# A mixture of experts on one core: result rows stored in table order and gathered by GpSimd, tokens sorted in two sets

## The diff under test

Blocks of results are now stored by plain transfers in the order of the block table. GpSimd gathers them back, one tile and one choice at a time, once the last block of a set is stored; the weights are applied on VectorE after the gather (`combine`), in the tokens' layout. The seven sorted batches form two sets, of three and four batches, each with its own region, counts, block table and result array: 13 and 16 groups. The first set's table is computed in the last attention step. The dense batch comes after both sets, under the second gather. Fourteen scatters instead of eleven are issued in each attention step, the rows carry no number and no weights, and four input buffers replace three. In the first set's groups VectorE also computes the second table and the eighth batch's routing. The core of the diff:

```diff
-NG = -(-(2 * TOKS + E * (BLK - 1)) // (BLK * GRP))
-NBLK = NG * GRP
-MOST = -(-TOKS // BLK)
-SPARE = NBLK - 2 * TOKS // BLK + 1
-CAP, YCAP = TOKS + BLK, TOKS + (E + SPARE) * BLK
-LOADS, STORES = 3, 4
-PP, PJ = 98, 53
-PARTS = (0, 14, 27, 40, 53)
-EACH = 11
+PHASES = ((0, 3), (3, NS))
+NG = tuple(-(-(2 * (hi - lo) * NW + E * (BLK - 1)) // (BLK * GRP)) for lo, hi in PHASES)
+G0 = (0, NG[0], NG[0] + NG[1])
+MOST = max(-(-(hi - lo) * NW // BLK) for lo, hi in PHASES)
+SPARE = max(n * GRP - 2 * (hi - lo) * NW // BLK for n, (lo, hi) in zip(NG, PHASES)) + 1
+CAP = max(hi - lo for lo, hi in PHASES) * NW + BLK
+REGION = E * CAP + SPARE * BLK
+LOADS, STORES = 4, 4
+EACH = 2 * NT
...
+        def fill(f):
+            sp.wait_ge(total_ready, f + 1)
+            for e in range(0, E, 4):
+                _, ends = nc.values_load_multi_w_load_instructions(
+                    total_i[0:1, f, e:e + 4], engines=[mybir.EngineType.SP], min_val=0,
+                    max_val=f * REGION + E * CAP - BLK,
+                    skip_runtime_bounds_check_because="an expert has fewer rows in a region than its CAP")
+                for j in range(4):
+                    sp.dma_start(x_d[bass.ds(ends[j], BLK), :], pad[:]).then_inc(pads_stored[f], 16)
...
+        def store_y(g, f):
+            sp.wait_ge(y_ready, g + 1)
+            n = g - G0[f]
+            sp.dma_start(y_d[f][n * GRP * BLK:(n + 1) * GRP * BLK, :].rearrange("(j p) c -> p j c", p=BLK),
+                         yb[g % STORES][:]).then_inc(y_stored[g % STORES], 16)
+        fill(0)
+        sp.wait_ge(h2_ready, NB)
+        store_rows(NB - 1, h2_d, h2_stored)
+        for f, (lo, hi) in enumerate(PHASES):
+            sp.wait_ge(table_ready, f + 1)
+            sp.wait_ge(x_scattered[f], (hi - lo) * NT * 2 * 16)
+            sp.wait_ge(pads_stored[f], (E + 1) * 16)
+            for g in range(G0[f], G0[f + 1]):
+                load_rows(g, f)
+                if g >= G0[f] + 5:
+                    store_y(g - 5, f)
+                if g == 8:
+                    fill(1)
+            for g in range(G0[f + 1] - 5, G0[f + 1]):
+                store_y(g, f)
...
+        def store_out(b):
+            sp.wait_ge(fin_done, b + 1)
+            store_rows(b, out[b], out_stored)
+        for b in range(NS):
+            store_out(b)
...
         def scatter_x(n):
             b, k, t = n // (2 * NT), n // NT % 2, n % NT
             if n % (2 * NT) == 0:
-                pool.wait_ge(rw_ready, b + 1)
                 pool.wait_ge(slots_ready, b + 1)
             rows = tile_n(t)
             nc.gpsimd.indirect_dma_start(x_d, bass.IndirectOffsetOnAxis(ap=slot_i[0:rows, b, k, t:t + 1], axis=0),
-                                         xrow[0:rows, b, t, :], None).then_inc(x_scattered, 16)
+                                         xrow[0:rows, b, t, :], None).then_inc(x_scattered[b >= PHASES[1][0]], 16)
...
-        for g in range(NG):
-            pool.wait_ge(y_ready, g + 1)
-            for j in range(GRP):
-                nc.gpsimd.indirect_dma_start(
-                    y_d, bass.IndirectOffsetOnAxis(ap=goes_to[g % STORES][:, j:j + 1], axis=0),
-                    yb[g % STORES][:, j, :], None).then_inc(y_stored[g % STORES], 16)
+        def gather_y(b):
+            if b >= 4:
+                pool.wait_ge(fin_done, b - 3)
+            for k in range(2):
+                for t in range(NT):
+                    rows = tile_n(t)
+                    nc.gpsimd.indirect_dma_start(
+                        yg[b % 4][0:rows, k, t, :], None, y_d[b >= PHASES[1][0]],
+                        bass.IndirectOffsetOnAxis(ap=y_i[0:rows, b, k, t:t + 1], axis=0)).then_inc(y_loaded[b], 16)
+        pool.wait_ge(yg_ready, 1)
+        for f, (lo, hi) in enumerate(PHASES):
+            pool.wait_ge(yi_ready, f + 1)
+            for k in range(STORES):
+                pool.wait_ge(y_stored[k], len(range(k, G0[f + 1], STORES)) * 16)
+            for b in range(lo, hi):
+                gather_y(b)
...
+        for f in range(2):
+            first, end = G0[f], G0[f + 1]
+            x_high(first)
+            for g in range(first, end + 1):
+                if g == 7:
+                    dispatch_weights(NB - 1)
+                if g + 1 < end:
+                    x_high(g + 1)
+                if g > first:
+                    prod_out(g - 1)
+                if g < end:
+                    silus(g)
+                if g == 9:
+                    spread_weights()
+                if g == 11:
+                    weights_in()
...
+            if b == NB - 2:
+                pe.wait_ge(table_ready, 1)
...
+            if b == NB - 1:
+                sum_up(0)
...
+            if b == NB - 1:
+                tables(0)
...
-        dispatch_t()
-        sum_up()
-        tables()
         pe.wait_ge(w_split, 1)
-        pe.wait_ge(table_ready, 1)
-        pe.wait_ge(x2_ready, NB)
+        chosen_by = {}
+        for f in range(2):
+            first, end = G0[f], G0[f + 1]
+            pe.wait_ge(table_ready, f + 1)
+            x_in(first)
+            chosen_by[first] = experts_of(first)
+            for g in range(first, end + 2):
+                if g < end:
+                    hidden(g)
+                if g + 1 < end:
+                    chosen_by[g + 1] = experts_of(g + 1)
+                    x_in(g + 1)
+                if first <= g - 1 < end:
+                    prod_in(g - 1)
+                if g - 2 >= first:
+                    project(g - 2)
+                if g == 1:
+                    sum_up(1)
+                if g == 3:
+                    tables(1)
+                if g == 8:
+                    dispatch_t()
+        pe.wait_ge(y_ready, G0[2])
         for c in range(2):
...
+        def read_tables(f):
+            bank, n, (lo, hi) = (4, 7)[f], NG[f] * GRP, PHASES[f]
+            dve.wait_ge(table_ps, f + 1)
+            of = slice(G0[f] * GRP, G0[f + 1] * GRP)
+            nc.vector.tensor_copy(first_i[:, of], ps[0:1, bank, 0:n])
+            nc.vector.tensor_copy(expert_i[:, of], ps[0:1, bank, n:2 * n]).then_inc(table_ready, 1)
+            m = (hi - lo) * 2 * NT
+            at_x = slot[:, lo:hi, :, :].rearrange("q b k t -> q (b k t)")
+            chain.link(tt(above[:, 0:m, :], at_x.unsqueeze(2).broadcast_to([TW, m, E - 1]),
+                          cap_row[0:TW, f, 1:E].unsqueeze(1).broadcast_to([TW, m, E - 1]), ALU.is_ge))
+            chain.link(tt(above[:, 0:m, :], above[:, 0:m, :], jump[0:TW, 0:E - 1].unsqueeze(1).broadcast_to([TW, m, E - 1]),
+                          ALU.mult))
+            chain.link(nc.vector.tensor_reduce(moved[:, 0:m], above[:, 0:m, :], AX.X, ALU.add))
+            nc.vector.scalar_tensor_tensor(y_i[:, lo:hi, :, :].rearrange("q b k t -> q (b k t)"), at_x,
+                                           float(-f * REGION), moved[:, 0:m], ALU.add, ALU.subtract
+                                           ).then_inc(yi_ready, 1)
...
+            if b == NB - 1:
+                count_blocks(0)
...
+            if b == NB - 1:
+                read_tables(0)
...
+        def y_out(g):
+            dve.wait_ge(out_done, g + 1)
+            if g >= STORES:
+                dve.wait_ge(y_stored[g % STORES], (g // STORES) * 16)
+            nc.vector.tensor_copy(yb[g % STORES][:], ps[:, 1, 0:GRP * C].rearrange("q (j c) -> q j c", c=C)
+                                  ).then_inc(y_ready, 1)
+        def combine(b):
+            y = yg[b % 4]
+            dve.wait_ge(y_loaded[b], 2 * NT * 16)
+            chain.link(tt(y[:], y[:], dw[:, b, :, :].unsqueeze(3).broadcast_to([TW, 2, NT, C]), ALU.mult))
+            chain.link(tt(y[:, 0, :, :], y[:, 0, :, :], y[:, 1, :, :], ALU.add))
+            tt(h_all[:, b, :, :], h_all[:, b, :, :], y[:, 0, :, :], ALU.add).then_inc(fin_done, 1)
+        for f in range(2):
+            first, end = G0[f], G0[f + 1]
+            x_low(first)
+            for g in range(first, end + 2):
+                if g + 1 < end:
+                    x_low(g + 1)
+                if g < end:
+                    products(g)
+                if g - 2 >= first:
+                    y_out(g - 2)
+                if g == 2:
+                    count_blocks(1)
+                if g == 4:
+                    read_tables(1)
+                if g == 5:
+                    for part in range(0, 6):
+                        route(NB - 1, part)
+                if g == 6:
+                    for part in range(6, 11):
+                        route(NB - 1, part)
+                if g == 7:
+                    dispatch()
+        for b in range(PHASES[0][1]):
+            combine(b)
...
+                combine(3)
...
-        def shares(g):
-            meta = xin[g % LOADS][:, :, C:XR].rearrange("q j r -> q r j")
-            dve.wait_ge(xb_loaded[g % LOADS], (g // LOADS + 1) * GRP * 16)
-            if g:
-                dve.wait_ge(share_ready, g)
-            mine = first_slot[:, g * GRP:(g + 1) * GRP]
```

(190 more changed lines are left out.)

196 lines of the change are left out of this document (84 added, 112 removed).

## The computation

```python
def tok(x):                       # windows of 9 frames, 742 tokens a batch
    score = einsum('nwsu,u->nws', tanh(qry[:, :, None, :] + key + b), v)
    return einsum('nwsc,nws->nwc', x_win, softmax(score, axis=2))

def attn(z):
    att = sigmoid(einsum('bnd,bmd->bnm', einsum('bnd,de->bne', z, q_weight), z))
    return einsum('bnm,bmd->bnd', att, z)

def ffn(z):                       # top 2 of 16 experts, 64 -> 128 -> 64
    top_probs, top_idx = top_k(softmax(z @ gate_w + gate_b), 2)
    dispatch = sum(one_hot(top_idx, 16) * (top_probs / sum(top_probs))[..., None], -2)
    hidden = silu(einsum('bsd,edh->bseh', z, w1)) * einsum('bsd,edh->bseh', z, w2)
    return einsum('bseo,bse->bso', einsum('bseh,eho->bseo', hidden, w3), dispatch)

h = tok(x)
h = h + attn(layernorm(h))
h = h + ffn(layernorm(h))
```

## Where the time went without the edit

| What | before |
|---|---|
| median of 3 runs | 487.9 us (486.93 to 488.29) |
| the profiled execution | 490.21 us, its span 488.5 us |
| granted TensorE clock, mean | 0.822 |
| busy: PE, DVE, ACT, POOL | 336.4, 287.3, 175.7, 250.6 us |
| chain that ended last, by engine | POOL 30%, PE 16%, issue 16%, DVE 14%, DMA 11% |

### Its profile

How to read it: one execution, slowest core, us unless ns; L and a number is a source line. 1 busy time by engine, 2 the same in 40 slices (tenths; PEclk the granted TensorE clock), 3 DMA queues, 4 the chain that set the end, 5 groups by cost and what they waited for, 6 DMA issues and landing times.

```text
span 488.5 us, 6664 instructions
## 1 busy us (share of the span) xinstructions
PE 336.4 (69%) x1967; PEld 239.1 (49%) x1967; DVE 287.3 (59%) x785; ACT 175.7 (36%) x287; POOL 250.6 (51%) x244
## 2 busy tenths in 40 slices
PE   5587785879898998898321649968876768775000
PEld 4343455744455555555221526647765758675000
DVE  1675996653758878788666437764555454443006
ACT  1178764553454543544111213323333333322000
POOL 3000051461711477877887677400777777777730
PEclk9788897597899999999655669996899797788555
DMA  3386002004021213212011981133222222221047
GB/s 58 65 140 100 1 0 65 0 1 89 16 49 32 58 35 65 53 34 38 20 32 26 177 172 24 19 77 102 50 63 58 50 62 51 54 57 29 25 115 225
DMA packets 62495, 29.15 MB, mean 60 GB/s; under 512 B 51855, under 2 KB 58494, under 8 KB 62362
## 3 DMA queue, kind: packets, MB, share of 16 engines
q1 hardware_dynamic: 55096, 22.49, 21.8%
q0 software_dynamic: 6784, 6.16, 5.4%
q10 hardware_dynamic: 580, 0.07, 0.1%
HBM read 15.11 MB, written 10.44 MB: 52 GB/s over the span
## 4 chain that ended last, share of the span: by engine, by line
POOL 30%; PE 16%; issue 16%; DVE 14%; DMA 11%; SPq 7%; ACT 6%; POOLq 0%; DVEq 0%; ACTq 0%
POOL x_d L480 12%; POOL y_d L494 12%; DMA db<-dt_d 3%; PE ps L1028 2%; POOL bn_s L460 2%; ACT th L536 2%; PE ps L1038 2%; DMA y<-y_d 2%; SPq L282 2%; PE ps L1029 2%; DMA xin<-x_d 2%; SPq L374 2%; POOL ln_s L455 2%; DVE th L1139 2%; PE ps L976 1%
## 5 line engine op out<-in xcount | busy, mean ns | idle before, releaser
L494 POOL DMA_INDIRECT y_d<-yb,goes_to x100 | 95.8, 958 | 60.2 <-DVE yb L1514 30.9
L480 POOL DMA_INDIRECT x_d<-xrow,slot_i x98 | 106.3, 1084 | 31.8 <-issue 31.8
L607 ACT ACTIVATE att<-ps 108x744 f32<-108x744 f32 (+1 forms) x56 | 43.3, 790 | 49.8 <-PE ps L853 49.6
L864 PE MATMUL ps<-att,xs 108*64 108x372 f32 (+1 forms) x224 | 49.1, 521 | 5.7 <-DVE o_t L1255 4.9
L448 POOL TENSOR_TENSOR ln_c<-h_all,ln_s 108x896 f32<-108x896 f32 x4 | 9.1, 2274 | 78.6 <-DVE ln_s L1180 76.0
L853 PE MATMUL ps<-q_s,k_hi 128*108 128x372 f32 (+1 forms) x112 | 42.9, 383 | 1.8 <-DVE q_s L1248 1.8
L684 ACT CAST xg<-ps 64x512 fp32r<-64x512 f32 x25 | 14.5, 578 | 79.5 <-PE ps L976 79.5
L853 PE MATMUL ps<-q_s,k_lo 128*108 128x372 f32 (+1 forms) x112 | 38.6, 345 | 0.0
L995 PE MATMUL ps<-w_hi,xg 128*128 x100 | 32.6, 351 | 6.5 <-DVE xg L1483 6.5
L1139 DVE TENSOR_TENSOR th<-qb,kx 128x756 f32<-128x756 f32 x36 | 31.3, 939 | 6.7 <-PE ps L771 3.7
L853 PEld LDWEIGHTS ps<-q_s,k_hi 128*108 128x108 f32 (+1 forms) x112 | 19.8, 177 | 30.4 <-issue 27.9
(11 more groups left out here) (210 smaller groups left out, 729.8 us busy)
## 6 DMA issues: line engine op xcount, KB each, us to landing
xin<-x_d SPq DMA_DIRECT2D x100, 34.0 KB, 1.7
xs<-xn_all SPq DMA_DIRECT2D x16, 189.0 KB
db<-dt_d SPq DMA_DIRECT2D x4, 744.0 KB, 11.4
w_f<-in_L_ffn_w SPq DMA_DIRECT2D x4, 512.0 KB
y<-y_d SPq DMA_DIRECT2D x6, 318.5 KB
y_d<-yb,goes_to POOLq DMA_INDIRECT x100, 2.2
x_d<-xrow,slot_i POOLq DMA_INDIRECT x98
xk<-in_x SPq DMA_DIRECT2D x8, 174.0 KB
```

The lines of the kernel that those rows point to most:

```text
L480: nc.gpsimd.indirect_dma_start(x_d, bass.IndirectOffsetOnAxis(ap=slot_i[0:rows, b, k, t:t + 1], axis=0), xrow[0:rows, b, t, :], None).then ...
L494: nc.gpsimd.indirect_dma_start(y_d, bass.IndirectOffsetOnAxis(ap=goes_to[g % STORES][:, j:j + 1], axis=0), yb[g % STORES][:, j, :], None). ...
L607: nc.scalar.activation(att[n][0:tile_n(j)], ps[0:tile_n(j), 2 * n:2 * n + 2, 0:NQ], ACT.Sigmoid).then_inc(sig_done, 1)
L864: last = nc.tensor.matmul(ps[h * C:(h + 1) * C, 6, 0:NQ], xs[par][0:m, j, 0, :], att[n][0:m, h, :], start=(j == 0), stop=(j == NT - 1))
```

## On the chip

Run time went up by 5.2%.

The changed kernel takes 514.38 us (median of 4 runs, 512.84 to 521.08) against 488.1 us before: a ratio of 1.0522, 95% interval 1.047 to 1.0575. It is slower, as forecast, but by 26 us instead of 5, and outside the range. The profiled execution took 514.68 us, with a span of 512.9 us (before: 488.5).

A forecast was written before the change was run, and what follows sets the result against it. GpSimd's one-after-another indirect transfers were taken to bound attention and the expert stage. Experts from about 283 us, first set to 341, second to 412, gathers 414 to 485, plus 8 us: 493 us, range 477 to 510.

The forecast's parts named there:

- Filling, draining and table work of the first set: In the first expert set, beside its 13 groups: about 9 us, with the table work on VectorE.
- the gap between the sets: Between the two expert sets: the second set starts some 5 us after the first ends at 341 us.
- the last of these powers: End of attention: 15 more scatters before it, at 1.41 us each, put it 21 us later; experts begin at about 283 us.
- the first set of 13 groups: First expert stage: 13 groups at 3.8 us plus about 9 us of filling, draining and table work, ending at 341 us.
- the second set 66 us: Second expert stage: 16 groups at 3.8 us plus 5 us, ending at 412 us.
- 56 gathers 71 us: GpSimd behind the second set's last stored row: 56 gathers at about 1.28 us, from 414 to 485 us, dense under them.
- the rest 8 us: End of the kernel, behind the gathers: landing, last combination and output add 8 us.
- landing of the last result: Between the second set's end at 412 us and its first gather: the last row is stored at 414 us.
- The strongest way to the other side: Both expert stages: four loads in flight, no GpSimd in the loop, 3.3 us a group, 14 us less together, 479 us.

## Afterwards

### Why the direction was right and the size wrong

The forecast of 493 us had the path right: the second set's gathers start only behind its last stored block, and they end the kernel. Three sizes in its sum failed. Filling, draining and table work of the first set got 9 us, and the set took 10.6 us longer than forecast; the gap between the sets got 5 us and took 10.9; a gather got 1.28 us and took 1.40, 7.2 us over 56 of them.

The main cause of the 26 us by which the kernel became slower is where the gathers can start. In the kernel before, GpSimd scattered each group's result to the tokens while the next groups ran; 19.7 us after its last store the kernel ended. A gather picks rows from anywhere in a set's table, so it has to wait for the set's last block. GpSimd waited 61.2 us for the two last blocks, and the second set's 56 gathers then took 78.3 us (426.78 to 505.03); the dense batch was finished at 475 us, 30 us before them. With the same gathers freed from that wait, by reading an array of zeros stored earlier, the kernel took 491.34 us instead of 514.38; its output leaves out the sorted experts' results.

The second cause is the order in attention. With eleven scatters a step put back, nothing else changed, the kernel took 500.85 us instead of 514.38; with fourteen a step the kernel before took 511.13 us instead of 489.37. GpSimd computes, behind each step's scatters, the power that ends a batch's norm; in the five steps with scatters of the kernel after it has no idle time but its own issue, and the routing waits for the power. Both repairs were measured alone; whether their 14 and 23 us add up was not tried. What the change gives, experts that start 47.8 us earlier (278.8 instead of 326.6; the dense batch no longer stands ahead of them) and 11.8 us less behind the last indirect transfer, is less than the 78.3 us of gathers and 5.8 us of a longer expert stage.

Point by point:

- The prediction put the last of these powers 21 us later and the first group at 283 us. Right: 18.8 us later, at 267.24, and the first group at 278.8.
- It gave the first set of 13 groups 58 us, with 3.8 us a group. The pace was better, 3.47 us (377.46 to 415.64 is eleven groups of the second set), but the set took 68.6 us (278.8 to 347.4). This term failed: 9 us for filling, draining and VectorE's table work were too few; at the measured pace they are 23.5 us. Between first and last group start lie 56.9 us where twelve times 3.47 are 41.6. Three intervals carry 11.3 of the 15.2 us: the block counts on VectorE (6.48 us between two groups), the table and index work (5.60) and the loads behind sixteen stores of zeros on the same queue (9.69). Only the last was tested: with those stores moved away it was 4.05 us. The two intervals of TensorE's timeline with the largest excess, first product of one group and of the next:

```profile
292.58 0.38 PE L1041 MATMUL ps<-w_hi,xg 128*128 x1 [0.20 <-DVE xg L1546]
...
299.06 0.56 PE L1041 MATMUL ps<-w_hi,xg 128*128 x1
...
317.61 0.38 PE L1041 MATMUL ps<-w_hi,xg 128*128 x1 [0.89 <-DVE xg L1546]
...
327.30 0.56 PE L1041 MATMUL ps<-w_hi,xg 128*128 x1
```

- It gave the gap between the sets 5 us; it was 10.9. This failed too. The forecast names neither of the dense batch's two transfers that lie there. The residual's four loads stand on SyncE's queue ahead of the second set's rows and take 5.7 us to issue; beside them the fetch of the spread weights (four transfers of 744 KB) keeps the transfer engines busy (share 0.85, 183 GB/s). With both moved away the rows were issued 6.6 us earlier and the gap was 4.9 to 5.0 us; which of the two costs how much was not tried. But in the second set rows landed in 14.24 us beside the fetch (the kernel took 519.44 us), and at the end of the set the last result landed 7.5 us later beside it (513.87 us). The kernel before paid for it too: its chain holds a wait of 16.19 us for the same transfers.
- It gave the second set 66 us: 65.7 measured. That is luck: sixteen groups at 3.47 us make 55.5 us where 3.8 us gave 61, and filling, draining and slower first groups took 10.2 us where 5 were forecast.
- It gave 56 gathers 71 us, at 1.28 us each, "near the 958 ns of a store plus its issue". They took 78.3, or 1.40 each. What failed is the row of the trace that the price was taken from: the store before had 128 rows of data, while the gather has the tiles of the scatter, and the scatter's line gave 1.41 us.
- It gave the rest 8 us: 7.9 measured.

The terms missed by -4.2, +10.6, +5.9, -0.3, +0.8 (landing of the last result, 2 forecast, 2.75 measured), +7.2 and -0.1 us: 19.9 together, from 493 to the span of 512.9; the device time of that execution is 1.8 us above its span. The strongest way to the other side, 3.3 us a group and 479 us, came close in the pace and was wrong in the end, because the pace governs only part of the expert stage.

None of the three repairs tried inside the expert stage brought the end forward beyond the noise. With the sixteen stores of zeros moved behind the first set's loads that set was 6 us shorter and the gap 5.3 us longer: the kernel took 514.2 us, not to be told from 514.38.

The Trainium skill, "DMA: Bandwidth & Descriptors", section "Issuing engines are not separate DMA queues", states that transfers started by ScalarE, SyncE or GpSimd run on the same 16 DMA engines and interleave. This case agrees: the fetch was issued by ScalarE, and rows and results issued by SyncE landed late beside it, in up to 14.24 us.

### What to carry to other kernels

A scatter can follow its producer block by block; a gather of scattered rows waits for the last block. Before one is replaced by the other, count what the engine that issues them has to do after that last block, and what work is left to cover it: here 78 us of gathers stood against 48 us of dense work. Transfers put ahead of a small value that the same engine computes for others hold up all that wait for it: 15 scatters cost 14 us in one kernel here and 22 in the other. A transfer put ahead of awaited loads on one queue does the same, and a large fetch moved elsewhere stays on the path if awaited loads or stores meet it there.

### What was not expected of the hardware

An indirect transfer of fewer rows was not cheaper on GpSimd here. In every seventh the tile is the short one of a batch, 94 rows, and it is the dearest. The timeline of GpSimd after (start us, us, engine, line; in brackets the idle time before):

```profile
434.07 1.00 POOL L499 DMA_INDIRECT yg<-y_d,y_i  x1 [0.30 <-issue]
435.38 1.48 POOL L499 DMA_INDIRECT yg<-y_d,y_i  x1 [0.30 <-issue]
...
443.86 1.00 POOL L499 DMA_INDIRECT yg<-y_d,y_i  x1 [0.31 <-issue]
445.16 1.49 POOL L499 DMA_INDIRECT yg<-y_d,y_i  x1 [0.30 <-issue]
```

A tile of 108 rows mostly takes 1.00 us, one of 94 rows 1.48, and a store of 128 rows took 0.958 before. The scatters show the same step, 0.98 and 1.49. No run changed the number of rows alone.

The Trainium skill, "DMA: Bandwidth & Descriptors", section "Why a DMA increments its semaphore by 16 and not by 1", states that a transfer is spread over the largest number of engines up to 16 that divides the slowest dimension of both its access patterns, with an exception for some direct copies issued by GpSimd.
TensorE's granted clock was 0.50 in the gap between the sets, the lower of its two levels (1.2 GHz), and TensorE had no work there. It was still 0.50 from 358 to 371 us and 1.00 from 375 us on. The first three groups behind the gap took 2.07 us for their eight products instead of about 1.24 later on, and came 4.39 us apart (360.84, 365.23, 369.63) instead of 3.47. The first set began with one such group; its second took 1.23 us.
